# Both masks ahead of the x transposes, and the late sequences' variances and scalars ahead of the next maxima

## The edit

Four things are done at once. On TensorE the second mask, which stood behind the x transposes, is written right behind the first. On VectorE the late sequences' variances and scalars move from the end of a step to the place in front of the first maxima; the scalars come one step later than the root instead of in its step, and the chain of a late sequence begins one step earlier. The rotation tables of layer 0, made in one go in retention turn 3, are made in six parts in turns 4 to 9. The two splits of w1 come two steps later.

```diff
-LATE_FROM, LATE_EVERY = TILES, 8
-LATE_ROOT = (4, 17)
-LATE_ROWS = (5, 17)
+LATE_FROM, LATE_EVERY = 3, 8
+LATE_ROOT = (5, 18)
+LATE_ROWS = (7, 19)
...
-        W1_AT = NT - 7, NT - 5
+        W1_AT = NT - 5, NT - 3
...
             # VectorE, late_work: in front of maxima(0)
                 turn = late_turn(t.n, LATE_SUM + 1, TILES)
                 if turn:
                     late_aggr(1, *turn)
+                for kind, behind in enumerate(LATE_ROOT):
+                    turn = late_turn(t.n, behind - 1)
+                    if turn:
+                        dve.wait_ge(ss_ready, t.back(1).done())
+                        late_variances(kind, turn[0])
+                    turn = late_turn(t.n, behind + 1)
+                    if turn:
+                        dve.wait_ge(step_done, t.back(2).done())
+                        late_scalars(kind, turn[0])
...
             # VectorE, late_rest: at the end of the step
-                for kind, behind in enumerate(LATE_ROOT):
-                    turn = late_turn(t.n, behind - 1)
-                    if turn:
-                        dve.wait_ge(ss_ready, t.back(1).done())
-                        late_variances(kind, turn[0])
-                    turn = late_turn(t.n, behind)
-                    if turn:
-                        dve.wait_ge(step_done, t.back(1).done())
-                        late_scalars(kind, turn[0])
...
             # VectorE, retention turns
-                if n == 3:
-                    dve.wait_ge(tables_in, 16 * N_TABLES)
-                    rotation(0)
+                if 4 <= n < 10:
+                    if n == 4:
+                        dve.wait_ge(tables_in, 16 * N_TABLES)
+                    rotation_part(0, n - 4)
+                if n == 10:
+                    dve.wait_ge(tab_ready, 1)
...
             # TensorE, step
                 mask(0)
+                if t.at(2) and t.layer:
+                    pe.wait_ge(stream, SEQS * (t.layer + 1))
+                mask(1)
                 if t.opens_pair():
...
                     last.then_inc(xT_done, 1)
                 if d.there():
                     pe.wait_ge(qkT_in, d.done(2))
-                if t.at(2) and t.layer:
-                    pe.wait_ge(stream, SEQS * (t.layer + 1))
-                mask(1)
                 scores()
```

More of the change, by code:

```diff
@@ L1205, in rotation, with rotation_part @@
             def rotation(l):
-                dve.wait_ge(attn_w_in, 16 * N_ATTN_W * (l + 1))
-                for w in range(2):
+                for k in range(6):
+                    rotation_part(l, k)
+                dve.wait_ge(tab_ready, l + 1)
+            def rotation_part(l, k):
+                w, part = divmod(k, 3)
+                if not k:
+                    dve.wait_ge(attn_w_in, 16 * N_ATTN_W * (l + 1))
+                if not part:
                     sc = qks_s[:, w, :].unsqueeze(1).to_broadcast([P, TILES, DH])
                     nc.vector.tensor_tensor(tab[:, :, 0, w, :], rot_s[:, :, 2 * w, :], sc, ALU.mult)
[L1211 to L1215, removed]
+                    return
+                a, b = ((0, 32), (32, 0))[part - 1]
+                sc = qks_s[:, w, b:b + 32].unsqueeze(1).to_broadcast([P, TILES, 32])
+                last = nc.vector.tensor_tensor(tab[:, :, 1, w, a:a + 32], rot_s[:, :, 2 * w + 1, a:a + 32], sc, ALU.mult)
+                if k == 5:
+                    last.then_inc(tab_ready, 1)
             def halves_of(a, b):
```

## The computation

```python
x = x + _layernorm(retention(_layernorm(x)))          # decayed q k^T v
y = _layernorm(x)
for l in range(2):                                    # _layer
    h = shift_token(y)
    q, k, v = split(h @ wqkv[l])                      # 8 heads of 64
    q, k = rotary_xpos(l2norm(q) * qs, l2norm(k) * ks)
    sim = mask(einsum('bhwid,bhwjd->bhwij', 8 * q, look_around(k)))   # windows of 64
    y = y + (softmax(sim) @ look_around(v)) @ wo[l]
    h = layernorm(shift_token(y)) * lg + lb
    a, g = split(h @ w1[l] + b1[l])
    y = y + (a * gelu(g)) @ w2[l] + b2[l]
out = x + _layernorm(y)
```

## Where the time went without the edit

| What | before |
|---|---|
| time, median of 3 runs (lowest to highest) | 1398.65 us (1398.64 to 1401.6) |
| the profiled execution: own time, span of its trace | 1400.99 us, 1399.0 us |
| PE busy | 1346.7 us (96%) |
| DVE, ACT, POOL busy | 1095.8, 1177.7, 1033.4 us (78%, 84%, 74%) |
| granted TensorE clock, mean | 0.996 |
| chain that ended last | PE 67%, ACT 17%, DVE 6%, issue 5%, POOL 3%, DMA 2% |

### Its profile

How to read it: one execution, slowest core, us unless ns; L and a number is a source line. 1 busy time by engine, 2 the same in 40 slices (tenths; PEclk the granted TensorE clock), 3 DMA queues, 4 the chain that set the end, 5 groups by cost and what they waited for, 6 DMA issues and landing times.

```text
span 1399.0 us, 42260 instructions
## 1 busy us (share of the span) xinstructions
PE 1346.7 (96%) x14991; PEld 1088.9 (78%) x15023; DVE 1095.8 (78%) x3163; ACT 1177.7 (84%) x3845; POOL 1033.4 (74%) x971
## 2 busy tenths in 40 slices
PE   7999999999999999999999999999999999989997
PEld 6987777777777777778887777777777777778885
DVE  5868889898999888865547788888888888875666
ACT  5768998989899999985656999999999999985775
POOL 5867887888888888872324888888788887882675
PEclk9999999999999999999999999999999999999999
DMA  5101211111111111101001211111111111100112
GB/s 159 53 9 36 60 38 36 44 36 37 40 38 36 38 42 36 41 15 41 0 1 27 58 37 42 37 38 44 37 43 36 41 38 36 43 21 1 31 31 61
DMA packets 73903, 53.91 MB, mean 39 GB/s; under 512 B 40060, under 2 KB 58464, under 8 KB 73696
## 3 DMA queue, kind: packets, MB, share of 16 engines
q1 hardware_dynamic: 72016, 49.70, 14.7%
q10 hardware_dynamic: 1680, 1.52, 0.4%
HBM read 9.26 MB, written 4.19 MB: 10 GB/s over the span
## 4 chain that ended last, share of the span: by engine, by line
PE 67%; ACT 17%; DVE 6%; issue 5%; POOL 3%; DMA 2%; SPq 0%; DVEq 0%; ACTq 0%; POOLq 0%
PE ps L1724 11%; ACT prob L740 10%; PE ps L1884 9%; PE ps L1761 8%; PE ps L1736 8%; PE ps L1785 6%; PE ps L1803 5%; PE ps L1849 5%; PE ps L1904 5%; PE ps L1750 3%; ACT sq L758 2%; PE ps L1825 2%; ACT va L807 2%; DMA x<-in_x_dram 2%; DVE x L1148 1%
## 5 line engine op out<-in xcount | busy, mean ns | idle before, releaser
L740 ACT ACTIVATE prob<-ps,smax 128x128 f32<-128x128 f32 x1024 | 366.7, 394 | 11.1 <-DVE smax L1367 11.1
L1373 DVE TENSOR_TENSOR sT<-ps,tab 128x512 f32<-128x512 f32 x512 | 325.6, 677 | 39.1 <-ACT sq L758 38.7
L592 POOL TENSOR_TENSOR prob<-prob,rsum 128x512 f32<-128x512 f32 x256 | 266.7, 1042 | 117.1 <-DVE rsum L1359 117.1
L577 POOL TENSOR_TENSOR qk_sum<-sT 128x1024 f32<-128x1024 f32 x128 | 303.3, 2370 | 44.1 <-DVE sT L1373 28.6
L1724 PE MATMUL ps<-wqkv_hl,hT 128*128 128x512 f32 x1152 | 329.8, 412 | 0.3 <-DVE hT L1411 0.3
L585 POOL TENSOR_TENSOR qk_sum<-qk_sum,rn 128x512 f32<-128x512 f32 x256 | 262.0, 1045 | 42.4 <-DVE rn L1430 37.1
L740 ACT ACTIVATION_READ_ACCUMULATOR prob<-ps,smax 128x1 f32 x1024 | 239.9, 234 | 0.0
L1724 PEld LDWEIGHTS ps<-wqkv_hl,hT 128*128 128x128 f32 x1152 | 197.7, 189 | 29.1 <-issue 0.9
L1367 DVE TENSOR_REDUCE smax<-ps 128x4 f32<-128x512 f32 x256 | 174.3, 681 | 57.3 <-PE ps L1761 57.2
L749 ACT ACTIVATE pT<-ps 128x512 f32<-128x512 f32 x256 | 163.1, 637 | 63.6 <-PE ps L1736 63.1
L1736 PE MATMUL ps<-id_f,prob 128*128 128x128 f32 x1024 | 165.0, 284 | 9.2 <-POOL prob L592 5.3
(11 more groups left out here) (219 smaller groups left out, 2468.5 us busy)
## 6 DMA issues: line engine op xcount, KB each, us to landing
vb<-va SPq DMA_DIRECT2D x224, 128.0 KB, 2.3
x<-in_x_dram SPq DMA_DIRECT2D x16, 256.0 KB, 2.8
xpair<-xf SPq DMA_DIRECT2D x64, 64.0 KB
xpair<-xf SPq DMA_DIRECT2D x64, 63.5 KB
out_dram<-x SPq DMA_DIRECT2D x15, 256.0 KB, 2.3
wqkv_s<-in_wqkv_dram SPq DMA_DIRECT2D x1, 768.0 KB, 4.4
wqkv_s<-in_wqkv_dram ACTq DMA_DIRECT2D x1, 768.0 KB, 4.3
w_s<-in_w_dram SPq DMA_DIRECT2D x2, 341.0 KB
```

The costliest lines, as they stand in the source:

```text
L577: nc.gpsimd.tensor_tensor(qk_sum[:, :, :], qk_c[:, :, :], qk_s[:, :, :], ALU.add).then_inc(summed, 1)
L592: nc.gpsimd.tensor_tensor(part, part, rsum[:, a * PAIRS:(a + 1) * PAIRS].unsqueeze(2).to_broadcast([P, PAIRS, P]), ALU.mult).then_inc(pn_r ...
L740: last = nc.scalar.activation(prob[:, j, :], ps[:, 3 + a, i * P:(i + 1) * P], ACT.Exp, bias=smax[:, j:j + 1], accum_out=psum_p[:, j:j + 1])
L1373: return nc.vector.tensor_tensor(dst[:, w, :].rearrange("p a (h d) -> p a h d", d=DH)[:, :, :, to:to + n], ps[:, w, :].rearrange("p a (h d ...
```

## On the chip

New time over old: 1.0040, so close to no change.

| What | before | after |
|---|---|---|
| time, median | 1399.29 us (5 runs, 1398.64 to 1401.6) | 1405.05 us (5 runs, 1404.77 to 1406.22) |
| ratio to before, 95% interval | | 1.0040 (1.0025 to 1.0055) |
| the profiled execution: own time, span | 1400.99 us, 1399.0 us | 1405.22 us, 1403.2 us |
| PE, DVE, ACT, POOL busy | 96%, 78%, 84%, 74% | 96%, 80%, 84%, 74% |

A forecast was written before the change was run, and what follows sets the result against it. An attention step was taken as a ring through TensorE, VectorE, ScalarE and TensorE again. Held operations 30 us, less masks 10 and emptied step end 6, gave +14 us: 1412 us predicted, range 1396 to 1424 us.

The forecast's parts named there:

- the small operations would be held behind GpSimd's sum: VectorE, before the first maxima: variances and means start behind GpSimd's 2.36 us sum and are held until it is through.
- each held operation costs 1.5 us, 30 us in all: Ten variances and ten means each hold the maxima back by about 1.5 us, adding 30 us in all.
- these operations stand in steps without a long addition: The ten variances and ten means were placed in steps that have no long addition on VectorE.
- the emptied end of the step gives back 6 us: End of VectorE's step: removing the small operations returns about half of their 0.5 to 0.9 us, twenty times, 6 us.
- the masks give 10 us: TensorE's x transposes: the second mask fills the wait in 32 of 64 pair-opening steps; scores start 0.3 us earlier, 10 us off.
- the tables and the w1 splits are worth 1 us either way: Rotation tables made in parts and the later split of w1: 1 us, faster or slower.
- The way to the other side: Small operations not held by GpSimd's sum, or fit into idle time: 1384 us; chance given for faster, 0.16.

## Looking back

### Why the prediction was right about the direction and wrong about the size

The main cause of the slowdown: in the twenty steps of layer 0 that now have a variance or a mean of the late sequences in front of the first maxima, this operation on 128x4 elements starts behind the start of GpSimd's sum of 2.4 us and is held until that sum is through. It took 1.4 to 2.3 us as a variance and 1.2 to 2.3 us as a mean, 36.3 us for all twenty against 13.2 us before. With the mask put back, so that these operations, the tables and the w1 splits were moved alone, the kernel took 1417.1 us against 1401.3 us, and the twenty steps became 25.4 us longer. With GpSimd's sum made to wait for them they took 0.15 to 0.23 us each, and the whole changed kernel 1387.5 us.

Point by point:

- That the small operations would be held behind GpSimd's sum, as the long addition was in the kernel before: right. The trace after shows each end on the end of the sum within 0.03 us, a reduction of the same 128x4 size in the same place took 0.15 us (1383.6 us for the kernel, with the epsilon and the mean's product left out), and with the order of the two engines turned round the same operations took 0.15 to 0.23 us. On this the Trainium skill, page "SBUF — State Buffer", section "Who interferes with whom", says that a VectorE instruction with two SBUF inputs, or one in a mode that uses both ports (which a tensor_scalar can take), and a GpSimd instruction that reads SBUF take turns, that the one which starts second is blocked until the first is done, and that a tensor_reduce never contends on this chip; the runs here agree, with 2.33, 2.08 and 0.15 us.
- That each held operation costs 1.5 us, 30 us in all: too much, and the step that failed. About 20 us net were measured. The ten in steps that open no pair cost 1.5 to 1.65 us; the ten in steps that open a pair only 0.9 to 1.0 us, because VectorE idles there 0.42 us for ScalarE's copy of x and subtracts for another 0.42 us while the sum is already running, so that the rest of the hold was 1.2 to 1.6 us. Together 25.4 us. The prediction had said that these cost less, and then priced all twenty alike. It also left out that the step right behind a held one is shorter: by 0.33 to 0.37 us in 17 of them, against the same kernel with reductions in place of the twenty operations. That these operations stand in steps without a long addition was wrong too: in the changed kernel eight of the twenty come behind a 128x128 addition. It changed little, since that addition started ahead of the sum and took 0.28 us.
- That the emptied end of the step gives back 6 us: about 2.5 us. With these operations, the tables and the w1 splits moved alone, the steps with none of the twenty became 7.9 us shorter, but most of that is the shortening behind a hold. With reductions in their place, so that none of the twenty is held, layer 0's attention was only 2.5 us shorter than with the masks alone. This came in steps that were held already: the long addition behind a step that had ended with a variance took 2.23 us before and 1.73 us then, and four such steps became 0.6 us shorter.
- That the masks give 10 us, from the 32 waits of 10.6 us that the list of TensorE's waits had for the matmuls of the x transposes: 11.9 us, 8.8 us in layer 1 and 3.1 us in layer 0. That the second mask fits into the wait was right; the count was not a count of gaps, and that the size came near is in part luck. The 32 waits are the steps in which the trace of before lacks a mask's matmul; in the others the mask's matmul has a modelled length of 0.39 us, which hides the wait. The gap stood in nearly every pair-opening step: all 31 of layer 1 behind its first step became 0.1 to 0.3 us shorter. With the mask moved alone the kernel took 1387.3 us against 1401.3 us, 14.0 us less; beside the late operations 20 of the 32 pair-opening steps of layer 0 are held by VectorE, and in those the earlier scores gain nothing, which the prediction did not ask about.
- That the tables and the w1 splits are worth 1 us either way: nothing in the traces speaks against it. The first step's `rn` came 0.2 us earlier, and the FFN between the layers was the same within 0.1 us. They were not run alone.

So the mechanism was right and the failed step is the price of the hold, about 10 us too high: the twenty steps' 25.4 us less some 5.4 us in the steps behind them is 20.0 us, and 20.0 - 11.9 - 2.5 is 5.6 us where the prediction had 30 - 10 - 6 = 14 us; 5.8 us were measured. The masks gave 2 us more than forecast and the emptied end 3.5 us less, two misses that partly cancel. Why the step behind a held one makes up some of the hold stays open. The split of the 7.9 us into 2.5 and 5.4 us is taken from the run with reductions and is good to about 0.5 us, an estimate. The way to the other side that the prediction named (nothing held, 1384 us) was priced well: 1383.6 us with reductions in their place, 1387.5 us with the order turned round. Its condition was not met.

### What to carry to other kernels

A small VectorE operation costs what GpSimd is doing when it starts: in front of a reduction that other engines wait for, put one that is not held, or let it start ahead of the long GpSimd operation. When a change joins a gain and a loss, run each alone, and don't expect the two to add: in a step that one engine holds, another's head start is worth nothing. When counting a wait of TensorE, compare the number of matmuls and of weight loads in front of it: where matmuls are missing from the trace, their time is listed as a wait. What can be gained is better read from the distance between two starts that stand in the trace, such as the transposes' and the scores' weights.

### What the runs showed of the hardware that was not expected

- The hold stands in the profile as duration and not as idle time or as a wait: an operation on 128x4 elements that takes 0.15 to 0.23 us by itself is shown as busy for up to 2.34 us, and the list of waits names no releaser. VectorE's busy share rose from 78% to 80% that way, with the same number of instructions (3163).
- A subtraction with one input in PSUM (the row of 255.26, 0.42 us) and statistics of 128x128 elements (the row of 255.60, 0.28 us) ran at their usual length while the same sum was running, between 254.83 and 257.19. So it was not GpSimd's being busy as such that held VectorE.
- GpSimd's scaling of the probabilities holds as well: with the order turned round, an addition that starts at 273.49, while GpSimd's multiplication of 272.89 runs until 273.94, took 0.59 us instead of 0.28 us.
